# The second layer's narrow cross attention rewritten in slots of one head group

## What was changed

The narrow cross attention gets a function of its own; the self attention keeps the one of before, which is shown above. The row statistics of all stages count on one semaphore. In the new function:

- the key copies carry a mask that repeats every 32 rows, so one GpSimd operation a batch makes them for all four groups; a group's scores are a matmul over its own 32 rows;
- scores have three PSUM buffers in place of two; probabilities and both halves have four; transposes trail the scores by two slots, weighing by four; the context is 77 wide in place of 128 in the transposes and both halves;
- the two one-row bias matmuls a batch are gone: a 128x128 bias is made once in the key preparation, and GpSimd adds it to x;
- the split of the values into three bfloat16 pieces, the scaling by the reciprocal and the residual addition go from VectorE to GpSimd, with a copy of the values and one of the output by ScalarE;
- the loops are written out; the loop runs over 20 rounds in place of 19, and the row scale of the first 12 batches is one piece at round 16 in place of eight steps spread over rounds 15 and 16.

Branches that only a self attention would take are left out of the diff.

```diff
@@ load_block
             sp.dma_start(m.headmask[:, :], d.headmask).then_inc(m.s_first, 16)
+            sp.dma_start(m.quarter[:, :], d.quarter).then_inc(m.s_first, 16)
...
@@ keys_block, TensorE
+            pe.wait_ge(s.bvb, 1)
+            pe.wait_ge(s.folded, 8)
+            pe.matmul(pF[0][:, 0, :], bv_rows[:, :], m.wo1[:, :], start=True, stop=False)
+            pe.matmul(pF[0][:, 0, :], m.ones[0:1, 0:128], m.bo1[:, :], start=False, stop=True).then_inc(s.bias, 1)
@@ keys_block, ScalarE
+            act.wait_ge(s.bias, 1)
+            act.activation(m.cross_bias[:, :], pF[0][:, 0, :], ACT.Copy).then_inc(s.biasc, 1)
@@ keys_block, VectorE
+            dve.tensor_copy(bv_rows[:, :], m.vec[:, BVX:BVX + 1].broadcast_to([128, 128])).then_inc(s.bvb, 1)
...
+def quarter_attention(nc, ctx, m, name, K, cross, loads=None):
+    s = Sems(nc, ctx, name, "xn xt xtc proj q km vp vf vx sc mx ex pt pt1 ptc pv red nrm ot otc y yc res "
+             + ("xb" if cross else "rope"))
+    wv, wo = (m.wv1, m.wo1) if cross else (m.wv0, m.wo0)
+    PSCALE = 2048.0
+    W = 3 * DK + 1
+    with ExitStack() as tmp, nc.Block() as block:
+        sb = lambda n, sh, dt=F32: tmp.enter_context(nc.sbuf_tensor(f"{name}_{n}", sh, dt))
+        pb = lambda n, sh, dt=F32: tmp.enter_context(nc.psum_tensor(f"{name}_{n}", sh, dt))
+        xn, xnT = sb("xn", [128, 2, 128]), sb("xnT", [128, 2, 128])
+        rot = sb("rot", [128, 2, 2, 128])
+        qk = sb("qk", [128, 2, 2, 128])
+        kmask = sb("kmask", [128, 2, HG, K])
+        vx = sb("vx", [128, 3, H, W], BF16)
+        vf, vr = sb("vf", [128, 2, H, DK]), sb("vr", [128, H, DK])
+        prob = sb("prob", [128, NG, HG, K])
+        p1, p2 = sb("p1", [128, NG, HG, 128], F16), sb("p2", [128, NG, HG, 128], F16)
+        mx = sb("mx", [128, 2, HG])
+        rec = sb("rec", [128, H])
+        raw, att, attT, y = sb("raw", [128, 128]), sb("att", [128, 128]), sb("attT", [128, 128]), sb("y", [128, 2, 128])
+        pS = [pb(f"pS{i}", [128, 512]) for i in range(3)]
+        pT = [pb(f"pT{i}", [128, HG, 128]) for i in range(2)]
+        pP, pX, pO = pb("pP", [128, 4, 128]), pb("pX", [128, 4, 128]), pb("pO", [128, 512])
+        XT, V, AT, Y = (pX[:, i, :] for i in range(4))
+        SC = lambda v: pS[v % 3][:, 0:HG * K].rearrange("p (a b) -> p a b", a=HG)
+        O = pO[:, 0:H * W].rearrange("p (h w) -> p h w", h=H)
+        heads = lambda x: x.rearrange("p (h w) -> p h w", h=H)
+        N = B + 4
+        group = lambda v: 0 <= v < NG * B
+
+        @block.tensor
+        def _(pe):
+            pe.wait_ge(m.s_causal, 2)
+
+            def score(v):
+                b, g = divmod(v, NG)
+                rows = slice(32 * g, 32 * g + 32)
+                wait(pe, s.q, b + 1)
+                wait(pe, s.km, b + 1)
+                wait(pe, s.ex, v - 2)
+                return pe.matmul(SC(v), qk[rows, b % 2, 0, :], kmask[rows, b % 2, :, :], start=True, stop=cross)
+
+            def scores(v):
+                if not group(v):
+                    return
+                if cross:
+                    score(v).then_inc(s.sc, 1)
...
+
+            def turn(v):
+                if group(v):
+                    wait(pe, s.ex, v + 1)
+                    wait(pe, s.ptc, v - 1)
+                    for i in range(HG):
+                        ins = pe.transpose(pT[v % 2][0:K, i, :], prob[:, v % NG, i, :], m.ident[:, :])
+                    ins.then_inc(s.pt, 1)
+
+            def weigh(v):
+                if group(v):
+                    b, g = divmod(v, NG)
+                    wait(pe, s.ptc, v + 1)
+                    if g == 0:
+                        wait(pe, s.vx, 4 * b + 5)
+                        wait(pe, s.red, 2 * b)
+                    for i in range(HG):
+                        h = HG * g + i
+                        pe.matmul(O[:, h, :], p1[0:K, g, i, :], vx[0:K, b % 3, h, :], start=True, stop=False)
+                        ins = pe.matmul(O[:, h, :], p2[0:K, g, i, :], vx[0:K, b % 3, h, :], start=False, stop=True)
+                    ins.then_inc(s.pv, 1)
+
+            pe.wait_ge(s.xn, 1)
+            pe.transpose(XT, xn[:, 0, :], m.ident[:, :]).then_inc(s.xt, 1)
+            for t in range(N):
+                v = NG * (t - 1)
+                scores(v)
+                turn(v - 2)
+                weigh(v - 4)
+                if valid(t):
+                    wait(pe, s.xtc, t + 1)
+                    if cross:
+                        wait(pe, s.q, t)
+                        pe.matmul(pP[:, 0, :], m.wq1[:, :], xnT[:, t % 2, :], start=True, stop=True).then_inc(s.proj, 1)
...
+                scores(v + 1)
+                turn(v - 1)
+                weigh(v - 3)
+                if valid(t):
+                    wait(pe, s.yc, t - 3)
+                    pe.matmul(V[0:K, :], m.ck[:, 0, t, :] if cross else xnT[:, t % 2, :], wv[:, :],
+                              start=True, stop=True).then_inc(s.vp, 1)
+                scores(v + 2)
+                turn(v)
+                weigh(v - 2)
+                if valid(t - 3):
+                    wait(pe, s.nrm, t - 2)
+                    wait(pe, s.vf, min(t + 1, B))
+                    wait(pe, s.yc, t - 3)
+                    pe.transpose(AT, att[:, :], m.ident[:, :]).then_inc(s.ot, 1)
+                scores(v + 3)
+                turn(v + 1)
+                weigh(v - 1)
+                if valid(t - 3):
+                    wait(pe, s.otc, t - 2)
+                    pe.matmul(Y, attT[:, :], wo[:, :], start=True, stop=True).then_inc(s.y, 1)
+                if valid(t + 1):
+                    wait(pe, s.xn, t + 2)
+                    wait(pe, s.vf, t + 1)
+                    pe.transpose(XT, xn[:, (t + 1) % 2, :], m.ident[:, :]).then_inc(s.xt, 1)
+
+        @block.vector
+        def _(dve):
+            def top(v):
+                if group(v):
+                    wait(dve, s.sc, v + 1)
+                    wait(dve, s.ex, v - 1)
+                    dve.tensor_reduce(mx[:, v % 2, :], SC(v), AX.X, ALU.max, negate=True).then_inc(s.mx, 1)
+
+            def rest(v):
+                if group(v):
+                    g = v % NG
+                    wait(dve, s.pt1, v + 1)
+                    wait(dve, s.pv, v - 3)
+                    dve.scalar_tensor_tensor(out=p2[0:K, g, :, :], in0=pT[v % 2][0:K, :, :], scalar=PSCALE,
+                                             in1=p1[0:K, g, :, :], op0=ALU.mult, op1=ALU.subtract).then_inc(s.ptc, 1)
+
+            normalise(dve, m, xn[:, 0, :], 0).then_inc(s.xn, 1)
+            for t in range(N):
+                v = NG * (t - 1)
+                if t == B:
+                    stats_done(dve, m, name, AHEAD)
+                if valid(t - 3):
+                    wait(dve, s.pv, 4 * (t - 2))
+                    wait(dve, s.nrm, t - 3)
+                    dve.reciprocal(rec[:, :], O[:, :, W - 1]).then_inc(s.red, 1)
+                    dve.tensor_reduce(heads(raw[:, :]), O[:, :, 0:3 * DK].rearrange("p h (j w) -> p h w j", j=3), AX.X,
+                                      ALU.add).then_inc(s.red, 1)
+                top(v)
+                rest(v - 3)
+                top(v + 1)
...
+                rest(v - 2)
+                if t == 1:
+                    for step in range(2):
+                        scale_step(dve, m, B // 2 if cross else 4, B, step)
+                top(v + 2)
+                if valid(t + 1):
+                    wait(dve, s.xt, t)
+                    normalise(dve, m, xn[:, (t + 1) % 2, :], t + 1).then_inc(s.xn, 1)
+                rest(v - 1)
+                top(v + 3)
+                if valid(t - 4):
+                    wait(dve, s.res, t - 3)
+                    row_stats(dve, m, t - 4)
+                rest(v)
+                if t == 1:
+                    for step in range(2, SCALE_STEPS):
+                        scale_step(dve, m, B // 2 if cross else 4, B, step)
+                if t == B:
+                    row_scale(dve, m, 0, AHEAD, rms=cross)
+            stats_done(dve, m, name, B)
+
...
+        @block.gpsimd
+        def _(pool):
+            def pieces(t):
+                value, out = vf[0:K, t % 2, :, :], vx[0:K, t % 3, :, :]
+                wait(pool, s.vf, t + 1)
+                wait(pool, s.pv, 4 * (t - 2))
+                pool.tensor_copy(out[:, :, 0:DK], value).then_inc(s.vx, 1)
+                wait(pool, s.vx, 4 * t + 2)
+                pool.tensor_tensor(vr[0:K, :, :], value, out[:, :, 0:DK], ALU.subtract).then_inc(s.vx, 1)
+                wait(pool, s.vx, 4 * t + 3)
+                pool.tensor_copy(out[:, :, DK:2 * DK], vr[0:K, :, :]).then_inc(s.vx, 1)
+                wait(pool, s.vx, 4 * t + 4)
+                pool.tensor_tensor(out[:, :, 2 * DK:3 * DK], vr[0:K, :, :], out[:, :, DK:2 * DK], ALU.subtract).then_inc(s.vx, 1)
+
+            pool.memset(vx[:, :, :, W - 1:W], 1.0).then_inc(s.vx, 1)
+            for t in range(N):
+                q = t % 2
+                if valid(t - 3):
```

(182 more changed lines are left out.)

## The computation

```python
def L1_xattn(queries, keys, values, Wq, bq, Wk, bk, Wv, bv, Wo, bo):   # queries = layernorm(x)
    q = heads(queries @ Wq + bq)           # (16, 16 heads, 128, 8)
    k = heads(keys @ Wk + bk)              # (16, 16 heads, 77, 8)
    v = heads(values @ Wv + bv)
    attn = softmax(q @ k.T / sqrt(8), axis=-1)
    return (attn @ v).merge_heads() @ Wo + bo
x = x + L1_xattn(layernorm(x), ctx, ctx, ...)
```

## The kernel as it stood

| what | before |
|---|---|
| time, median of 3 (lowest, highest) | 777.54 us (776.53, 782.49) |
| profiled execution, its span | 777.0 us, 775.2 us |
| mean granted TensorE clock | 0.955 |
| TensorE matmul busy over the span | 685.3 us (88%) |
| VectorE busy | 498.3 us (64%) |
| ScalarE busy | 452.5 us (58%) |
| GpSimd busy | 196.6 us (25%) |
| score groups of the narrow cross attention (64): first and last row maximum start | 434.3 and 560.9 us |

### Its profile

The page is one execution under the profiler, slowest core; times in us unless marked ns, Lnnn a source line. Parts: engine busy times, 40 slices in busy tenths (PEclk is TensorE's granted clock), DMA queues, the critical chain, the costliest instruction groups (busy, mean ns, idle before and its releaser), DMA issues. The chain is left out here.

```text
span 775.2 us, 15078 instructions
## 1 busy us (share of the span) xinstructions
PE 685.3 (88%) x4446; PEld 480.5 (62%) x4462; DVE 498.3 (64%) x1381; ACT 452.5 (58%) x1448; POOL 196.6 (25%) x262
## 2 busy tenths in 40 slices
PE   3899999988989999999646799999778999999998
PEld 1566666657446666666424477777545765768688
DVE  5888888895146656665798787787958870212223
ACT  1677777765355666557534488888736766243310
POOL 3444444420012221223221535344102220000000
PEclk9999999997899999999969699999969999999998
DMA  7200000000226565544000000000020000010101
GB/s 219 54 1 1 0 0 0 1 2 1 46 63 155 134 157 122 130 114 112 19 1 0 1 2 1 0 0 1 1 81 2 1 1 15 31 52 27 41 1 55
DMA packets 56081, 31.86 MB, mean 41 GB/s; under 512 B 2147, under 2 KB 54364, under 8 KB 56028
## 3 DMA queue, kind: packets, MB, share of 16 engines
q1 hardware_dynamic: 55307, 30.69, 15.6%
q10 hardware_dynamic: 720, 0.52, 0.2%
HBM read 20.07 MB, written 11.14 MB: 40 GB/s over the span
## 5 line engine op out<-in xcount | busy, mean ns | idle before, releaser
L573 POOL TENSOR_TENSOR self_kmask<-self_qk,headmask_s 128x512 f32<-128x512 f32 x64 | 66.0, 1061 | 78.0 <-DVE self_qk L517 78.0
L619 ACT ACTIVATE self_prob<-self_pS,self_mx 128x128 f32<-128x128 f32 x256 | 72.9, 369 | 21.8 <-DVE self_mx L521 21.3
L1354 DVE TENSOR_TENSOR eo<-ex_pE,b 64x512 f32 (+1 forms) x32 | 22.0, 689 | 90.3 <-PE ex_pE L1321 90.1
L897 POOL TENSOR_TENSOR wide_prob<-wide_prob,wide_rec 128x385 f32<-128x385 f32 (+1 forms) x48 | 41.9, 873 | 135.9 <-DVE wide_rec L849 135.9
L1336 ACT ACTIVATE ex_hT<-ex_pH,ex_b 128x512 f32<-128x512 f32 x64 | 41.5, 687 | 54.8 <-DVE ex_b L1347 41.4
L907 ACT ACTIVATE wide_prob<-wide_pS,wide_mx 128x77 f32<-128x77 f32 x256 | 61.1, 349 | 18.9 <-DVE wide_mx L842 18.6
L421 PE MATMUL self_pS<-self_kmask,self_qk 128*128 128x512 f32 x128 | 69.7, 627 | 2.6 <-POOL self_kmask L573 2.1
L619 ACT ACTIVATE cross_prob<-cross_pS,cross_mx 128x77 f32<-128x77 f32 x256 | 62.5, 337 | 11.2 <-DVE cross_mx L521 10.3
L1321 PEld LDWEIGHTS ex_pE<-w,ex_hT 128*128 128x128 f32 x512 | 58.3, 192 | 3.3 <-issue 3.3
L1321 PE MATMUL ex_pE<-w,ex_hT 128*128 128x128 f32 x512 | 58.3, 275 | 0.0
L1310 PE MATMUL ex_pH<-slotsT,w 128*128 (+1 forms) x128 | 56.2, 593 | 1.6 <-PEq L1129 1.6
(11 more groups left out here) (247 smaller groups left out, 1613.3 us busy)
## 6 DMA issues: line engine op xcount, KB each, us to landing
wide_mixed<-wide_mixed_hbm SPq DMA_DIRECT2D x16, 576.0 KB, 4.3
wide_mixed_hbm<-wide_made SPq DMA_DIRECT2D x10, 512.0 KB
w<-in_L_ffn_w_dram SPq DMA_DIRECT2D x16, 256.0 KB, 2.9
wide_mixed_hbm<-wide_made SPq DMA_DIRECT2D x6, 384.0 KB
x<-in_x_dram SPq DMA_DIRECT2D x4, 256.0 KB, 4.8
out_dram<-cb_res SPq DMA_DIRECT2D x4, 256.0 KB, 2.3
wide_mixed_hbm<-wide_made SPq DMA_DIRECT2D x6, 128.0 KB
wide_mixed_hbm<-wide_made SPq DMA_DIRECT2D x7, 104.0 KB
```

The lines of the kernel that those rows point to most:

```text
L573: pool.tensor_tensor(kmask[:, p, own, :], k.unsqueeze(1).broadcast_to([128, HG, K]), m.headmask[:, own].unsqueeze(2).broadcast_to([128, HG ...
L619: ins = act.activation(prob[:, g % 2, i, 0:K], SC(g)[:, i, :], ACT.Exp, bias=mx[:, g % 2, i:i + 1])
L897: pool.tensor_tensor(heads(t, g), heads(t, g), rec[:, t % 2, own(g)].unsqueeze(2).broadcast_to([128, HEADS[g], C2]), ALU.mult).then_inc(s. ...
```

## Forecast, written ahead of the run

TensorE and the handover around it set the pace: a batch goes from 8.0 to 7.2 to 7.3 us, 0.75 us x 16 saves 12 us, less 3 given back: 768 us, 8 times in 10 between 757 and 779.

## Measured

The edit cost 9.3% of the run time.

The changed kernel takes 849.3 us (median of 4, 847.52 to 852.65), the kernel before in the same comparison 777.03 us (776.02 to 782.49): the ratio is 1.0927, with a 95% interval of 1.0894 to 1.096. The profiled execution spans 848.2 us in place of 775.2, at a mean granted TensorE clock of 0.843 in place of 0.955.

A forecast was written before the change was run, and what follows sets the result against it.

The forecast's parts named there:

- at full clock: Cross attention, steady stretch: TensorE busy 89.81 of 96 us, 7.48 us a batch, at full clock, the base for the changed kernel's sum.
- The waits between engines: Chain from transpose to weighing: two slots in place of one bring TensorE's waits for VectorE's low halves nearly to nothing.
- TensorE's work a batch at full clock, 7.2 us: Cross attention: 7.48 us, less 0.93 for two bias matmuls, plus 0.64 for mixing row counts, gives 7.2 us a batch.
- The 8.0 us a batch: Cross attention before the change: time of a batch in the steady stretch, expected to fall to 7.2 to 7.3 us.
- ScalarE and VectorE: Cross attention: ScalarE gains a copy, at about 7.0 us a batch, below TensorE; VectorE falls to about 5.3 us.
- The price of changing the row count: 32-row scores between 128-row transposes: eight late starts a batch in place of four, 0.16 us each, 0.64 us more.
- The strongest way to the slower side: Each 32-row score matmul drains the array, 0.3 us a change: batch 8.4 us, kernel 788; slower by over 1%: 0.13.
- The row scale in one piece: VectorE ahead of the last low halves: up to 5.8 us of small operations, of which 2 to 3 us count.

## Looking back

### Why the prediction was wrong

The forecast was 768 us, between 757 and 779, and faster; measured were 849.3 us, 9.3% slower.

**The main cause: the stage never left the low TensorE clock.** The scores of a head group now stream through 32 rows of the array and not 128. The stage before ends in small work, so the cross attention is entered at a granted clock of 0.50 (1.2 GHz) in both kernels. Before, it rose to 1.00 near 440 us; now it stays at 0.50 for about 200 us, with TensorE 100% busy. Making the scores over 128 rows again, with the rest of the change kept, brought 1.00 back and 764.8 us. Giving the old kernel 32-row scores and nothing else took 1.00 away and made it 841.2 us.

**The step that failed: "at full clock".** The forecast read that TensorE ran at full clock in the steady stretch, took 7.48 us of work a batch, and carried the clock over unchanged while it altered what the matmuls are made of. The clock isn't a constant of the stage: it is granted anew after the low entry, by what the first batches give it to do.

**The waits between engines.** The forecast said that longer lags would remove TensorE's waits for the low halves, 0.5 us a batch. They are gone from the list of waits, in the changed kernel and in those of its variants that ran at full clock. Right.

**TensorE's work a batch at full clock, 7.2 us.** The sum was the old 7.48 us, less 0.93 for the two one-row bias matmuls, plus 0.64 for four more changes of row count at 0.16 us. With 128-row scores in four batches and 32-row ones in twelve, the clock stayed at 1.00 in the twelve and a batch took 7.16 us, with TensorE busy for all of a stretch of 80 us; that run kept the key copies of 16 heads on GpSimd. The total was right, in part by luck, as two of its parts erred against each other. By its own terms TensorE without any change of row count needs 5.9 us a batch (7.48 - 0.93 - 0.64); with 128-row scores throughout it was busy for 62.32 of 64 us, 6.3 us of a batch of 6.48. So by TensorE's busy time the eight changes came to about 0.85 us and not to 1.28: the rest of the work was sized 0.4 us too low and the changes as much too high. The 8.0 us a batch that the forecast started from is the mean of the stage with its slower ends; in the steady stretch the kernel before took 7.86 us (row maxima from 466.22 to 544.82 us, 40 slots). ScalarE and VectorE, forecast at 7.0 and 5.3 us a batch, were busy for 6.7 and 5.3 in the same 80 us.

**The price of changing the row count.** At full clock a steady batch took 7.16 us with 32-row scores and 6.48 us with 128-row ones: 0.68 us for eight changes, part of it hidden, as ScalarE was the busiest engine in the faster of the two. A 32-row matmul of 8 columns ahead of each 128-row score cost 0.30 us a slot and left the clock alone. The Trainium skill, "TensorEngine Tiling (Array Packing)", section "Key Properties", says that changing the tiling mode drains TensorE. These prices fit that; the late weight loads of the transposes bear it out only in part. At full clock they start 0.42 us late behind 32-row scores (16.3 us over 39 slots), but also 0.28 us behind 128-row ones (15.0 us over 53), where no row count changes at the scores. In the changed kernel, at half the clock, it is 0.82 us (42.0 us over 51 slots). In any case it is a cost of some tenths of a microsecond a slot, not the 5.5 us a batch between 7.16 and 12.66, the steady batch with 32-row scores at the high and at the low clock.

**The strongest way to the slower side** that the forecast named was this drain, at 0.3 us a change of rows and 788 us. It had the right part of the change and the wrong mechanism, and was 61 us short.

**The row scale in one piece.** The forecast allowed up to 5.8 us for it, of which 2 to 3 would count. In the kernel with 128-row scores, VectorE spends 541.25 to 547.27 us on it in one run of small operations, 6.0 us, ahead of the last three low halves. From the last row maximum to the next stage's first normalised rows it is 16.2 us there and 9.5 us in the kernel before. So the end of the stage gave back 6.7 us, with the additional round of drain, where the forecast had 3. The first and last pieces of it in the trace of that kernel:

```profile
540.66 0.67 DVE L779 SCALAR_TENSOR_TENSOR cross_p<-cross_pT,cross_p 77x512 f16<-77x512 f32 x1
541.25 0.89 DVE L121 BATCH_NORM_AGGREGATE mv<-bn 128x2 f32<-128x6 f32 x12
542.18 0.17 DVE L123 TENSOR_SCALAR veps<-mv 128x12 f32<-128x12 f32 x1
...
547.10 0.17 DVE L135 SCALAR_TENSOR_TENSOR rstd<-rstd,veps 128x12 f32<-128x12 f32 x1
547.31 0.26 DVE L790 RECIPROCAL cross_rec<-cross_pO 128x16 f32<-128x16 f32 x1
547.48 0.49 DVE L791 TENSOR_REDUCE cross_raw<-cross_pO 128x128 f32<-128x384 f32 x1
547.89 1.27 DVE L779 SCALAR_TENSOR_TENSOR cross_p<-cross_pT,cross_p 77x512 f16<-77x512 f32 x2
```

**What stays open:** what it is in matmuls over few rows that the clock follows, their own share of the work or the full-row work that they displace; why 64-row scores in the old kernel (863.9 us) were slower than 32-row ones (841.2 us) at the same low clock; and whether the changed kernel would have been near its forecast in all 16 batches had the stage been entered at full clock, since no run entered it so. The nearest is the one with four batches of 128-row scores, 770.75 us.

### What to carry to other kernels

Before a matmul is cut to fewer rows, look at what the granted clock does where its stage begins: if the stage before leaves it low, full-row work may have to bring it up first. Here four batches of it were enough, 770.75 us against 849.3, with TensorE never idle while the 32-row scores ran. A TensorE that is 100% busy is no sign of full clock; read the clock beside the busy time, stage by stage. A matmul over 32 rows isn't shorter than one over 128 (both have passes of 0.42 us at full clock), so the smaller operand saves work elsewhere only, here on GpSimd, which wasn't the limit.

### What the runs showed of the hardware that was not expected

The granted clock depends on its past. The same 32-row score loop ran at 0.50 for about 200 us after a low entry, and at 1.00 for 80 us after four batches of 128-row scores. With a 128-row matmul beside each 32-row one it rose too, but over 40 us after the first scores, in place of 7.

Work that was thrown away made the kernel faster: 128 more passes over 128 rows took 27.4 us off, 849.3 to 821.9 us. And 64 rows held the clock down as 32 did.
